# Weighing the second choices' rows on GpSimd in a gated two-layer block with routed experts

## What was changed

GpSimd multiplies the second choices' rows of a half by their weights in place, in four instructions, once both transfers of the half have landed. VectorE adds the first choices' rows as before, then waits for GpSimd, and adds the weighed rows of all four tiles in one instruction.

```diff
+        comb_ready, second_ready = sem("comb_ready"), sem("second_ready")
...
+            def weigh_second(layer, m):
+
+                pool.wait_ge(comb_ready, layer + 1)
+                pool.wait_ge(y_in[m], 32 * (layer + 1))
+                for t in range(TB * m, TB * m + TB):
+                    last = pool.tensor_scalar(ytok[:, 1, t, :], ytok[:, 1, t, :], comb[:, 1, t:t + 1], None, ALU.mult)
+                last.then_inc(second_ready, 1)
...
             give_back(0)
+            weigh_second(0, 0)
             power(9, rstd[:, 0:TB], half[:, 0:TB])
+            weigh_second(0, 1)
             power(10, rstd[:, TB:T], half[:, 0:TB])
...
             give_back(1)
+            for m in range(2):
+                weigh_second(1, m)
...
             def combine(layer, m):
 
                 dve.wait_ge(y_in[m], 32 * (layer + 1))
-                for c in range(2):
-                    for t in range(TB * m, TB * m + TB):
-                        last = dve.scalar_tensor_tensor(out=xres[:, t, :], in0=ytok[:, c, t, :], scalar=comb[:, c, t:t + 1],
-                                                        in1=xres[:, t, :], op0=ALU.mult, op1=ALU.add)
-                        if c == 0:
-                            do(last, t == TB * m + TB - 1)
-                last.then_inc(res_done, 1)
+                part = slice(TB * m, TB * m + TB)
+                for t in range(TB * m, TB * m + TB):
+                    do(dve.scalar_tensor_tensor(out=xres[:, t, :], in0=ytok[:, 0, t, :], scalar=comb[:, 0, t:t + 1],
+                                                in1=xres[:, t, :], op0=ALU.mult, op1=ALU.add), t == TB * m + TB - 1)
+                dve.wait_ge(second_ready, 2 * layer + m + 1)
+                dve.tensor_tensor(xres[:, part, :], ytok[:, 1, part, :], xres[:, part, :], ALU.add).then_inc(res_done, 1)
                 dve.wait_ge(res_done, 2 * layer + m + 1)
...
-                do(dve.tensor_tensor(comb[:, 1, :], comb[:, 0, :], e, ALU.mult), False)
+                dve.tensor_tensor(comb[:, 1, :], comb[:, 0, :], e, ALU.mult).then_inc(comb_ready, 1)
+                dve.wait_ge(comb_ready, layer + 1)
```

## What the kernel has to compute

```python
# layer 0
top_vals, top_idx = jax.lax.top_k(logits, TOP_K)                  # TOP_K = 2
rw = jax.nn.softmax(top_vals.astype(jnp.float32), axis=-1).astype(x.dtype)
combine = jnp.sum(rw[..., None] * jax.nn.one_hot(top_idx, NUM_EXPERTS, dtype=x.dtype), axis=1)
...
out = jnp.einsum('ne,nec->nc', combine, eo)
# layer 1
top_val, top_idx = jax.lax.top_k(logits, 2)
top_w = jax.nn.softmax(top_val, axis=-1)
...
yr = jnp.einsum('end,ne->nd', yE, w)
return (ys + yr).reshape(B, T, Dm)
# around them
x = x + jnp.tanh(g_ffn[0]) * _L0_ffn_ref(_layernorm(x, axis=-1), ...)
...
x = x + jnp.tanh(g_ffn[1]) * _L1_ffn_ref(_layernorm(x, axis=-1), ...)
```

## Baseline

| what | value |
|---|---|
| time, median of 3 runs (lowest to highest) | 457.11 us (456.52 to 457.68) |
| the profiled execution: its time, its span | 454.4 us, 452.8 us |
| busy: TensorE | 390.0 us, 86% |
| busy: VectorE | 236.3 us, 52% |
| busy: ScalarE | 150.8 us, 33% |
| busy: GpSimd | 135.6 us, 30% |
| chain that ended last: TensorE, VectorE, GpSimd | 66%, 22%, 2% |
| the additions of `combine` (L1150) on that chain | 2% |

### Its profile

How to read it: one execution, slowest core, us unless ns; L and a number is a source line. 1 busy time by engine, 2 the same in 40 slices (tenths; PEclk the granted TensorE clock), 3 DMA queues, 4 the chain that set the end, 5 groups by cost and what they waited for, 6 DMA issues and landing times.

```text
span 452.8 us, 5765 instructions
## 1 busy us (share of the span) xinstructions
PE 390.0 (86%) x1828; PEld 291.5 (64%) x1828; DVE 236.3 (52%) x647; ACT 150.8 (33%) x306; POOL 135.6 (30%) x168
## 2 busy tenths in 40 slices
PE   8669999796899999999469789998569999999950
PEld 4456555475379999997257545555465699999940
DVE  8665638875453333342669923366672244444424
ACT  4544223200043333335123355553110244444410
POOL 6123200344853333333000000000627034544550
PEclk9969999988899999999858999999787999999985
DMA  6992000001125556510800000000001246657404
GB/s 210 345 293 71 0 1 1 0 14 38 49 62 186 187 187 191 174 63 2 324 2 0 1 0 0 2 0 0 32 20 49 62 156 228 212 190 229 130 0 139
DMA packets 34480, 43.60 MB, mean 96 GB/s; under 512 B 4079, under 2 KB 28564, under 8 KB 34452
## 3 DMA queue, kind: packets, MB, share of 16 engines
q1 hardware_dynamic: 31252, 38.89, 27.9%
q0 software_dynamic: 3200, 4.35, 2.8%
HBM read 33.63 MB, written 11.94 MB: 101 GB/s over the span
## 4 chain that ended last, share of the span: by engine, by line
PE 66%; DVE 22%; issue 3%; DMA 3%; POOL 2%; ACT 2%; POOLq 0%; SPq 0%; DVEq 0%
PE ps L747 23%; PE ps L760 12%; PE ps L715 8%; PE ps L1054 7%; PE ps L710 4%; DVE rcp L1120 4%; DVE mx L1529 4%; PE ps L956 2%; DVE xres L1150 2%; PE ps L1044 2%; PE ps L898 2%; DMA qkv<-ys 1%; DVE zx L1103 1%; PE ps L947 1%; POOL rstd L427 1%
## 5 line engine op out<-in xcount | busy, mean ns | idle before, releaser
L747 PE MATMUL ps<-xT,wgt 128*128 128x256 f32 x468 | 120.2, 380 | 1.1 <-ACT xT L530 0.6
L487 POOL DMA_INDIRECT ys<-probs,ids x68 | 66.6, 979 | 105.6 <-DVE probs L1195 48.6
L747 PEld LDWEIGHTS ps<-xT,wgt 128*128 128x128 f32 x468 | 80.1, 191 | 7.6 <-issue 1.5
L760 PEld LDWEIGHTS ps<-wgt,qkv 128*128 128x128 f32 x468 | 70.2, 191 | 6.5 <-DVE qkv L1177 0.4
L760 PE MATMUL ps<-wgt,qkv 128*128 128x128 f32 x468 | 71.0, 275 | 0.2 <-DVE qkv L1177 0.2
L715 PE MATMUL ps<-ident 128*128 128x512 f32 (+2 forms) x132 | 56.8, 590 | 6.0 <-DVE ckv L1475 4.4
L1177 DVE SCALAR_TENSOR_TENSOR qkv<-ps,wgt,probs 128x256 f32<-128x256 f32 x57 | 27.6, 484 | 48.0 <-ACT probs L550 48.0
L1175 DVE TENSOR_TENSOR qkv<-ps,probs 128x256 f32<-128x256 f32 x60 | 25.5, 425 | 47.9 <-PE ps L760 24.8
L715 PEld LDWEIGHTS ps<-ident 128*128 128x128 f32 x132 | 29.0, 229 | 28.9 <-issue 20.4
L561 ACT ACTIVATE probs<-ps 128x512 f32<-128x512 f32 x54 | 31.9, 597 | 45.8 <-PE ps L948 31.4
L476 POOL DMA_INDIRECT xs<-zx,pos x32 | 31.2, 975 | 47.8 <-DVE pos L1318 39.5
(11 more groups left out here) (240 smaller groups left out, 510.0 us busy)
## 6 DMA issues: line engine op xcount, KB each, us to landing
wgt<-in_W SPq DMA_DIRECT2D x19, 643.0 KB, 4.2
wgt<-in_W SPq DMA_DIRECT2D x15, 768.0 KB, 4.5
xg<-xs SPq DMA_DIRECT2D x34, 136.0 KB, 4.0
xs<-fill SPq DMA_DIRECT2D x1, 2584.0 KB, 25.7
qkv<-ys SPq DMA_DIRECT2D x8, 256.0 KB, 3.7
xs<-fill SPq DMA_DIRECT2D x1, 2040.0 KB, 17.1
ys<-probs,ids POOLq DMA_INDIRECT x68
xres<-in_x SPq DMA_DIRECT2D x2, 256.0 KB, 3.4
```

Source lines behind the costliest of these rows:

```text
L487: pool.indirect_dma_start(ys[layer][:, :], bass.IndirectOffsetOnAxis(ap=ids[:, g % RY, h:h + 1], axis=0), yrow[:, g % RY, h, :], None, bou ...
L747: last = pe.matmul(ps[:, s % 4, k * TW:(k + 1) * TW], w[:, (k * blocks + j) * P:(k * blocks + j + 1) * P], tokens, start=True, stop=True)
L760: last = pe.matmul(ps[:, 4 + job % 2, h * P:(h + 1) * P], hid[:, s % 4, h * P:(h + 1) * P], w, start=(j == 0 and h == 0), stop=(j == block ...
```

## Timing with the edit

The edit cost 2.2% of the run time.

The change made the kernel slower: 466.24 us (464.75 to 468.73, four runs) against 457.39 us (456.52 to 458.11, four runs) for the kernel before, a ratio of 1.0218 with a 95% interval from 1.0167 to 1.0269. The two medians lie 8.85 us apart. The ratios in this document compare fast runs alone, without the executions that were some per cent longer at a lower granted clock, and they are not quotients of the two medians. The profiled execution after took 468.73 us, with a span of 466.6 us; it is the longest of the four, and about 4.8 us of its span were lost before layer 0's additions, in stages that the change leaves as they were. So the two spans are not subtracted here; stages are.

What follows compares the result with a forecast made beforehand. VectorE was taken to bound the kernel where the change acts; saving 0.47 us a half, 1.9 us over four, gave 455.2 us. Waits for GpSimd left 1.1 us of that: 456.0 us, range 454.7 to 458.3 us.

Steps and rivals of the forecast that it cites:

- What VectorE saves comes off the end nearly one for one: All halves: VectorE's saving, 1.15 us of additions replaced by one of 0.68 us, shortens the kernel's end almost fully.
- A multiplication costs what a copy does, 289 ns: GpSimd's weighing in each half: four multiplications take at most 1.16 us, level with VectorE's first four additions at 1.15 us.
- run ahead: Layer 1: GpSimd can start the second half's multiplications early, so little waiting was expected there.
- The wait in layer 0 costs only itself: First half of layer 0: VectorE's expected wait for GpSimd, 0.2 to 0.5 us, was counted at its own length.
- One addition of 128x512 costs 0.68 us: End of each half on VectorE: one addition replaces the second four, sized from a two-input operation of 0.68 us.
- The second half of layer 0 has slack: Second half of layer 0: GpSimd starts weighing while VectorE still scales, so there is slack.
- the saving that was summed: Each half, if GpSimd is in time: 0.47 us saved, 1.9 us over four halves.
- The other side: engines taking turns, 458.7 us: Shared memory adds GpSimd's 1.16 us per half; three halves lose 0.7 us each, one gains 0.5; slower by over 0.3%: 0.18.

## Review

### Why the prediction was wrong

The main cause of the measured loss is the end of the program, where each engine runs an instruction named DRAIN and SyncE waits for the other engines. GpSimd's drain is over only 8.24 to 8.26 us after its last instruction; this held in all eight traces, whether that was a scatter, a multiplication or the write of a constant. Before the change GpSimd's last scatter ended at 440.1 us, so that its drain was over at 448.4 us, hidden behind the last store (SyncE's drain, after its wait for the store, was over at 452.4 us). With the change GpSimd multiplies until 458.1 us, its drain ends at 466.4 us, and the program waits 5.0 us for it after the last store (461.4 us). A write of 128x1 constants on GpSimd after VectorE's last addition, added to the kernel before with nothing else changed, made it 463.33 us against 455.73 us, a ratio of 1.0186 (1.0109 to 1.0262), and GpSimd's drain ended 5.9 us after SyncE's. The same write placed where VectorE begins those additions let it end only 1.1 us after SyncE's. With the change in layer 1 alone it took 463.70 us.

- **What VectorE saves comes off the end nearly one for one.** This step failed first. It held that the end is set by the additions and the store, and looked at what VectorE gives back. It did not ask which engine now works last, and what the program still waits for on that engine. That is 5.0 us of the 8.85 us.
- **A multiplication costs what a copy does, 289 ns.** It took 593 ns even where VectorE stood still, 613 ns in the median and up to 846 ns beside VectorE's additions. Four took 2.46 us instead of 1.16 us, and the wait in the first halves was 1.35 us instead of 0.2 to 0.5 us. In layer 1, GpSimd could not run ahead either: its eight multiplications took 5.30 us in one piece, and the second half waited 0.78 us. The additions of layer 1 became 6.17 us instead of 4.67 us, a loss of 1.5 us. This term of the sum, four multiplications in 1.16 us, was mis-sized by a factor of two. The Trainium skill, in "GPSIMD Engine Reference", section 3 on performance versus the Vector engine, has GpSimd roughly half as fast as VectorE at elementwise work. The trace agrees: GpSimd started one such multiplication about every 0.6 us, and VectorE a weighted addition of the same shape, which is not the same operation, about every 0.29 us.
- **The wait in layer 0 costs only itself.** It was counted at its own length. The first half came 1.1 us later, and the stages after it then ran longer by another 1.5 to 3.3 us. TensorE had waited 6.3 us for the first rows instead of 5.3 us, and from 4 to 24 us after layer 0's first addition it was at its lower level of 1.2 GHz throughout (granted clock 0.50, against 0.57 in the kernel before and 0.68 at most in a trace whose first half there is as before). With the change in layer 0 alone the stretch from layer 0's first addition to VectorE's last was 234.5 us; with layer 0 unchanged it was 231.8, 231.6 and 230.1 us in three traces. Four needless additions on VectorE in the same place, which delay TensorE by 0.9 us with no new work on GpSimd, gave 234.3 us and the same clock (0.50). So the delay does it and not GpSimd's work. That the low clock makes up the whole of the extra time was not tested. In the traces of the kernel before and after, the three parts are 5.0 us at the end, 1.5 us in layer 1's additions and 2.7 us from layer 0's first addition to layer 1's first: 9.2 us, against 8.85 us between the medians.
- **One addition of 128x512 costs 0.68 us.** It took 0.69 us where GpSimd was idle: right.
- **The second half of layer 0 has slack.** Right in kind, though not the saving that was summed: it waited 0.20 us and was 0.15 us shorter than before, where 0.47 us was the most to be had. With the change in that half alone, the kernel was not measurably changed (457.46 against 457.54 us).
- **The other side: engines taking turns, 458.7 us.** The direction was right and the mechanism mostly wrong. GpSimd working at the same time as VectorE was to add its whole time to a half. Each does slow the other: a weighted addition on VectorE took 345 to 352 ns before and as much as 456 ns with the change, and GpSimd's multiplication took 593 to 597 ns by itself and as much as 846 ns beside VectorE. But they did not take turns: four additions took 1.36 us beside GpSimd, 0.2 us longer than before. The Trainium skill, in "GPSIMD Engine Reference", section 1, Specifications, has GpSimd's memory interfaces shared with VectorE, with contention where a VectorE instruction has two inputs in on-chip memory. The trace agrees, by these numbers. The slowing is a small part of the loss.

### What to carry to other kernels

Before work is moved to an engine that was done early, look at the rows of the program's end: an engine whose drain is hidden today may be the last one tomorrow, and the chain of waits and the busy shares do not show it; compare the span's end with the end of the last busy instruction and the last store. For an engine's cost take a row of the same operation; where there is only one of a simpler operation, double it (here a copy took 289 ns and a multiplication 593 ns or more) and see whether the sum still holds. And a delay that lengthens an idle stretch of TensorE can cost more than its length: here 0.9 to 1.1 us became 2.5 us or more in the traces, with the granted clock low for longer.

### What the runs showed of the hardware

GpSimd's drain at the program's end was over 8.24 to 8.26 us after its last instruction, in eight traces, for three kinds of last instruction, and the program's end waited for it where it came last. What it does in that time no record shows, and this stays open.

A delay of 0.9 to 1.1 us in front of TensorE's first work after layer 0 cost some 3 us by the end (234.3 and 234.5 us against 230.1 to 231.8 us from layer 0's first addition to VectorE's last, one trace of each kernel; by the times of ten runs with a 0.9 us delay the loss is 0.9 to 4.5 us). The granted clock goes with it: 0.50 to 0.51 against 0.57 to 0.68 from 4 to 24 us after layer 0's first addition, and 0.66 from 44 to 54 us after it, where four of five traces without the delay had 1.00 and one had 0.83. Why the clock fell that second time was not tested.
